# A state-space scan on four engines: the product of a state put between the halves of the next scan, a logarithm put between two decays, and TensorE's front work at the head of a state

## The chip, the cores and the metric

One Trainium2 chip, one core of it. The time is device microseconds of one launch, the median of the runs shown. The profile is that of one execution, taken by the hardware profiler; times inside it are microseconds from its first instruction.

## What is computed

Two layers over 16 sequences of 512 tokens with 128 features: linear attention and a mixture of experts, then a state-space layer (Mamba) and a second mixture of experts, each with a residual and a layer norm. The change touches the state-space layer alone:

```python
def _selective_ssm(x, x_proj_w, dt_proj_w, dt_proj_b, A_log, D):
    xp = x @ x_proj_w.T
    dt_raw = xp[..., :1]; B = xp[..., 1:17]; C = xp[..., 17:]
    dt = jax.nn.softplus(dt_raw @ dt_proj_w.T + dt_proj_b)      # 256 channels
    dA = jnp.exp(jnp.einsum('bld,dn->bldn', dt, -jnp.exp(A_log)))   # 16 states
    dBx = (dt * x)[..., None] * B[:, :, None, :]
    def step(h, inp):
        dA_t, dBx_t, C_t = inp
        h = dA_t * h + dBx_t
        return (h, jnp.einsum('bdn,bn->bd', h, C_t))
    ...
    return y + x * D
xz = x @ in_proj_w.T
xi, z = jnp.split(xz, 2, axis=-1)
xc = silu(causal_conv(xi, conv_w, conv_b))        # 4 taps
y = _selective_ssm(xc, ...) * silu(z)
x = layernorm(x + y @ out_proj_w.T)
```

## The kernel before

The state-space stage works on one sequence after another. The 256 channels are two halves `h` of 128 partitions; time runs along the free dimension (512). For each of the 16 states `n` of a sequence:

- ScalarE (`decay(s, n)`) writes exp(dt·A_n) of each half into `da_ps[h]`, one PSUM bank per half, so the decay of state n+1 can be written only when the scan of state n has read that half.
- GpSimd (`spread_u`) writes `dbx[n % 4]` = u·B_n for both halves in one instruction, two states ahead.
- VectorE runs one scan per half into `hst`, and, for the 12 states that are not in `ON_POOL = (1, 4, 7, 10)`, the product of the state with C_n (`prod`, both halves in one instruction of 1024 columns). C_n was spread over the partitions by TensorE (`spread_c` into `cb_ps[k % 2]`). For the 4 states in `ON_POOL` GpSimd does the product (`weigh_c`).
- TensorE adds the product into `y_ps` with an identity matrix (`add_state(s, n)`, two fp32 matmuls of 512 columns, each of two passes). `prod` has two buffers for VectorE's states.

The stage is software-pipelined over sequences. In one iteration `s` is the sequence that is scanned, `f` the next one, whose front is prepared (layer norm apply `x2`, transpose `x2T`, the convolution in two halves of ten passes each, `xc`, the projections, dt, u), `m` the one just scanned, which is finished (`gated(m)`: y2 = silu(z)·y; `skip_term(s)` puts x·D into `y_ps` once y2 has read it; `out_proj(m)`; layer norm statistics `stats_of` at state 3; `x3o` at state 5), and `ahead` the one after `f`, whose rows are loaded. Iterations -1, 0, 1 and 14, 15, 16 are written out; iterations 2 to 13 run in a hardware loop of six rounds with two iterations each.

The order on each engine is written out by hand, state by state; every engine is an in-order queue, and semaphores join them. In the kernel before, in one state n:

- VectorE: scan h0, scan h1, then `gated(m)` (n = 0), statistics (n = 3), `front(f, n)` (xc at 4 and 6, zs at 11 and 14), statistics of `ahead` (n = 14), and last the product of state n.
- TensorE: `add_state(m, 15)` (n = 0), `spread_c(s, n+1)`, `skip_term(s)` (n = 1), `add_state` of earlier states, `residual(m)` (n = 0), `front(f, n)`, and `out_proj(m)` (n = 1).
- ScalarE: both decays of state n+1, then `front(f, n)`; its Ln stands at n = 10. At n = 5 the four `x3o` follow the front.
- GpSimd: `scale_shift(m)` (n = 4), `spread_u(s, n+2)`, `weigh_c`, dt after this at n = 12, u at n = 13.

`s.at(per, k)` is the semaphore count that belongs to sequence s; inside the hardware loop it is worked out in registers.

Of the kernel before, what the change touches and what calls it, by code (L numbers as in the profile page):

```python
# [18 lines left out]
ALU = mybir.AluOpType  # L19
# [27 lines left out]
MAGIC = 12582912.0  # L47
TAKEN = -3.0e38
# [5 lines left out]
ND = NS - NP  # L54
# [65 lines left out]
def build(nc, t, out):  # L120

    ctx = ExitStack()
    with ctx:
# [477 lines left out]
        def _(gp):  # L601
# [136 lines left out]
            def iteration(f, s, m, ahead):  # L738
                for n in range(NS):
                    if m and n == 4:  # L740
                        scale_shift(rs2, nm2, mv2, m, m_mv, m_rs, x3_rdy)
                    if s and n < NS - AHEAD:
                        spread_u(s, n + AHEAD)
# [4 lines left out]
                    if f and n == 12:  # L748
                        gp.wait_ge(dtl_rdy, f.at(1, 1))
                        need(gp, da_rdy, f.at(NS * NH, -NS * NH))  # L750
                        need(gp, u_rdy, f.at(1, -1))
                        gp.tensor_tensor(dt_[f.par][:, :, :], dtr[:, :, :], dta[:, :, :], ALU.add).then_inc(dt_rdy, 1)
                    if f and n == 13:
                        gp.wait_ge(dt_rdy, f.at(1, 1))
                        gp.wait_ge(xc_rdy, f.at(NH, NH))
                        need(gp, dbx_rdy, f.at(NS, -NS))
                        gp.tensor_tensor(u[f.par][:, :, :], dt_[f.par][:, :, :], xc[f.par][:, :, :], ALU.mult).then_inc(u_rdy, 1)  # L757
# [47 lines left out]
        def _(act):  # L805
# [64 lines left out]
            def front(s, n):  # L870
                if n == 0:
                    act.wait_ge(f_rs, s.at(4, 4))
# [40 lines left out]
                if n == 10:  # L913
# [3 lines left out]
            def decay(s, n):  # L917
                if n == 0:
                    act.wait_ge(dt_rdy, s.at(1, 1))
                for h in range(NH):  # L920
                    need(act, scan_rdy, s.at(NS * NH, NH * (n - 1) + h + 1))
                    act.activation(da_ps[h][:, 1:SEQ], dt_[s.par][:, h, 1:SEQ], ACT.Exp, scale=aneg[:, h, n:n + 1]  # L922
                                   ).then_inc(da_rdy, 1)

            def iteration(f, s, m, ahead):
                for n in range(NS):
                    if s and n < NS - 1:
                        decay(s, n + 1)
                    if f and n == NS - 1:
                        decay(f, 0)  # L930
                    if f:
                        front(f, n)
                    if m and n == 5:
                        act.wait_ge(m_rs, m.at(4, 4))
# [71 lines left out]
        def _(pe):  # L1006
# [178 lines left out]
            def iteration(f, s, m, ahead):  # L1185
                for n in range(NS):
                    if m and n == 0:
                        add_state(m, NS - 1)
                    if s and n < NS - 1 and n + 1 not in ON_POOL:
# [542 lines left out]
```

## Time and profile before

| | us |
|---|---|
| median of 3 runs | 2022.53 (2022.27 to 2023.74) |
| the profiled execution's own time | 2023.91 |
| its span (first to last instruction) | 2022.2 |
| VectorE busy | 1401.4 |
| TensorE matmul busy | 1417.2 |
| GpSimd busy | 1289.4 |
| ScalarE busy | 946.0 |
| first and last scan of the stage | 547.4 and 1523.9 |

The stage holds 512 scans, 976 us from the first to the last. In the stretch 600 to 1500 us VectorE is busy 90% and GpSimd 89% of the time, TensorE some 80 to 89% of each 100 us, ScalarE some 52 to 63%. So no engine is far from full there, and the order in which the queues hand work to each other decides the length of an iteration.

### The profile page before, as it was taken

The page shows a single profiled execution, that of the slowest core. Times are in us where ns is not written, and L with a number is a line of the kernel's source. Part 1 is how long each engine was busy: PE and PEld are TensorE (multiplying, and loading weights), DVE is VectorE, ACT ScalarE, POOL GpSimd, SP SyncE. Part 2 cuts the span into 40 slices and gives each one's busy share as a digit, 9 for nine tenths or more (in the row PEclk, how much of TensorE's full clock was granted, in tenths as well). Part 3 has the DMA queues.
Part 4 walks back from the last instruction along what each step waited for, and adds up shares of the span by engine and source line. Part 5 has one row for each costly group of instructions (what it writes and reads, how often), then busy time and mean ns, then how long its engine had stood idle before and what let it go on. Part 6 is the DMA issues. An engine that isn't in the chain of part 4 may idle for free.

```text
span 2022.2 us, 22039 instructions
## 1 busy us (share of the span) xinstructions
PE 1417.2 (70%) x5321; PEld 841.6 (42%) x5321; DVE 1401.4 (69%) x2613; ACT 946.0 (47%) x1607; POOL 1289.4 (64%) x925
## 2 busy tenths in 40 slices
PE   4777500243589887889878899788876877999770
PEld 3566400132234433334333344333433656888660
DVE  3766595411299998998988989899993555355552
ACT  2433200010456555665556665566643445777550
POOL 2110200376399988998888988899880175666775
PEclk8989755555799999999999999999987889999885
DMA  5333326433331322332223312233113026899861
GB/s 144 111 103 114 102 43 181 103 42 43 119 112 57 116 83 111 121 106 68 78 111 121 114 60 79 110 121 116 59 57 96 12 78 187 264 264 275 237 179 51
DMA packets 215269, 229.96 MB, mean 114 GB/s; under 512 B 24457, under 2 KB 182217, under 8 KB 210761
## 3 DMA queue, kind: packets, MB, share of 16 engines
q1 hardware_dynamic: 192392, 203.28, 31.7%
q0 software_dynamic: 22784, 25.71, 6.3%
q14 instruction: 67, 0.54, 0.1%
q8 instruction: 26, 0.43, 0.1%
HBM read 168.37 MB, written 62.95 MB: 114 GB/s over the span
## 4 chain that ended last, share of the span: by engine, by line
PE 29%; DVE 21%; POOL 17%; issue 16%; SPq 6%; ACT 4%; DMA 4%; DVEq 1%; POOLq 0%; ACTq 0%
DVE hst L1487 10%; PE bank L1168 7%; POOL dbx L726 6%; POOL yg L787 4%; PE bank L1123 4%; SPq L459 3%; DMA wv<-packed_weights 2%; PE bank L1231 2%; PE bank L1033 2%; PE bank L1234 2%; PE bank L1245 1%; PE bank L1252 1%; PE bank L1253 1%; POOL xe L660 1%; DVE prod L1503 1%
## 5 line engine op out<-in xcount | busy, mean ns | idle before, releaser
L1487 DVE TENSOR_TENSOR_SCAN hst<-bank,dbx 128x512 f32<-128x512 f32 x512 | 592.1, 1206 | 53.2 <-ACT bank L922 38.4
L726 POOL TENSOR_TENSOR dbx<-u,ball 128x1024 f32<-128x1024 f32 x256 | 615.9, 2481 | 4.7 <-POOL u L757 2.8
L1168 PE MATMUL bank<-prod,ident 128*128 128x512 f32 x1024 | 505.7, 630 | 20.5 <-DVE prod L1503 16.7
L922 ACT ACTIVATE bank<-dt,aneg 128x511 f32<-128x511 f32 x512 | 347.9, 689 | 329.9 <-DVE hst L1487 329.6
L1168 PEld LDWEIGHTS bank<-prod,ident 128*128 128x128 f32 x1024 | 204.3, 202 | 255.4 <-issue 203.0
L1503 DVE TENSOR_TENSOR prod<-hst,bank 128x1024 f32<-128x1024 f32 x192 | 233.6, 1217 | 18.7 <-DVE hst L1487 13.2
L776 POOL DMA_INDIRECT sorted_rows<-x,row_of x128 | 123.5, 965 | 135.9 <-DVE past L1618 68.4
L735 POOL TENSOR_TENSOR prod<-hst,call 128x1024 f32<-128x1024 f32 x64 | 159.6, 2493 | 69.0 <-DVE hst L1487 68.9
L1152 PE MATMUL bank<-parts,sel_c 128*128 128x512 bf16 x192 | 75.3, 393 | 115.2 <-DVE prod L1503 114.6
L787 POOL DMA_INDIRECT yg<-expert_rows,row_of x128 | 128.8, 1006 | 38.0 <-issue 37.7
L621 POOL TENSOR_SCALAR rstd<-mv 128x4 f32<-128x4 f32 x16 | 3.7, 229 | 198.4 <-DVE mv L1307 198.4
L1123 PE MATMUL bank<-x2T,inc 128*128 128x512 f32 x256 | 116.9, 600 | 0.0
L1527 DVE SCALAR_TENSOR_TENSOR hg<-bank,wv,ha 128x256 f32<-128x256 f32 x96 | 42.1, 480 | 101.2 <-ACT ha L956 81.0
L1152 PEld LDWEIGHTS bank<-parts,sel_c 128*128 128x128 bf16 x192 | 18.6, 98 | 186.5 <-DVE prod L1503 145.3
L857 ACT ACTIVATE xeT<-bank 128x512 f32<-128x512 f32 x8 | 4.8, 597 | 191.4 <-PE bank L1083 191.4
L1077 PE MATMUL bank<-ident,idxf 32*128 32x32 f32 x1 | 0.3, 283 | 130.7 <-DVE idxf L1414 130.7
L657 POOL COPY ixg<-idx 128x4 uint32 (+1 forms) x8 | 2.1, 261 | 133.1 <-DVE idx L1416 133.1
L1252 PE MATMUL bank<-wv,hg 128*128 128x128 f32 x384 | 75.5, 279 | 3.7 <-ACT yu L978 3.4
L1123 PEld LDWEIGHTS bank<-x2T,inc 128*128 128x128 f32 x256 | 49.4, 193 | 63.0 <-issue 63.0
L1253 PE MATMUL bank<-wv,hgb 128*128 128x128 f32 x384 | 75.4, 279 | 0.0
L1252 PEld LDWEIGHTS bank<-wv,hg 128*128 128x128 f32 x384 | 63.0, 195 | 6.8 <-ACT yu L978 3.6
L668 POOL DMA_INDIRECT resid_rows<-ye,ixs x32 | 50.8, 1586 | 16.3 <-issue 13.7
(250 smaller groups left out, 2794.5 us busy)
## 6 DMA issues: line engine op xcount, KB each, us to landing
ball<-b_rows SPq DMA_DIRECT2D x32, 2048.0 KB, 7.2
wv<-packed_weights SPq DMA_DIRECT2D x96, 322.0 KB
call<-b_rows SPq DMA_DIRECT2D x16, 1024.0 KB, 9.6
xr<-sorted_rows SPq DMA_DIRECT2D x48, 256.0 KB
expert_rows<-yu SPq DMA_DIRECT2D x48, 256.0 KB
sorted_rows<-zero SPq DMA_DIRECT2D x2, 3584.0 KB
xg_rows<-xg SPq DMA_DIRECT2D x16, 320.0 KB, 2.6
xt<-in_x SPq DMA_DIRECT2D x16, 256.0 KB, 3.1
```

What stands on the lines that cost most here:

```text
L726: gp.tensor_tensor(dbx[n % NDB][:, :, :], u[s.par][:, :, :], ball[:, n:n + 1, :].to_broadcast([P, NH, SEQ]), ALU.mult).then_inc(dbx_rdy, 1)
L735: gp.tensor_tensor(prod[2][:, :, :], hst[2][:, :, :], call[:, k:k + 1, :].to_broadcast([P, NH, SEQ]), ALU.mult).then_inc(pprod_rdy, 1)
L776: gp.indirect_dma_start(xs_d[b][:, :], bass.IndirectOffsetOnAxis(row_of[:, c, k:k + 1], 0), x3[:, k, :], None).then_inc(sent[b], 16)
L787: gp.indirect_dma_start(yg[q % 2][:, k, c, :], None, y_d[b][:, :], bass.IndirectOffsetOnAxis(row_of[:, c, q * TT + k:q * TT + k + 1], 0)). ...
L922: act.activation(da_ps[h][:, 1:SEQ], dt_[s.par][:, h, 1:SEQ], ACT.Exp, scale=aneg[:, h, n:n + 1]).then_inc(da_rdy, 1)
L1123: last = mm(pb_ps[:, :], inc[:, k, tile(h)], x2T[:, k:k + SEQ], start=False, stop=(k == DCONV - 1))
L1152: mm(cb_ps[k % 2][:, :], sel_c[:, n, :], parts[s.par][:, :], start=True, stop=True).then_inc(cb_rdy, 1)
L1168: last = mm(y_ps[:, h, :], ident[:, :], from_[:, h, :], start=False, stop=(n == NS - 1), skip_group_check=True)
L1252: mm(yu_ps[:, tile(k)], hg[g % 2][:, tile(k)], w[:, W2A:W2B], start=True, stop=False)
L1253: last = mm(yu_ps[:, tile(k)], hgb[g % 2][:, tile(k)], w[:, W2B:BIAS], start=False, stop=True)
L1487: dve.tensor_tensor_scan(h_of[:, h, :], da_ps[h][:, :], dbx[n % NDB][:, h, :], 0.0, ALU.mult, ALU.add).then_inc(scan_rdy, 1)
L1503: tt(prod[k % 2][:, :, :], h_of[:, :, :], over_h(cb_ps[k % 2]), ALU.mult).then_inc(prod_rdy, 1)
```

## The change

- VectorE: the product of state n moves from the end of state n to between the two scans of state n+1 (`weigh(s, n-1)` after scan h0). The product of state 15 goes between the scans of state 0 of the next iteration, and with it `gated(m)` goes from state 0 to state 1.
- TensorE: `front(f, n)` moves to the head of the state, ahead of `spread_c`, `skip_term` and `add_state`, except at n = 4 and 6, where it stays at the end. `out_proj(m)` goes from the end of state 1 to the end of state 2, so behind the first half of the convolution, `front(f, 2)`.
- ScalarE: the front is placed after decay h1 as before, but at n = 8 and 11 between decay h0 and decay h1; the Ln goes from n = 10 to n = 11.
- GpSimd: dt and u go from the end of states 12 and 13 to the head of states 13 and 14.
- `RS = 4` names a constant that was a literal.

```diff
@@ GpSimd, iteration
+                    if f and n == 13:
+                        gp.wait_ge(dtl_rdy, f.at(1, 1))
...
+                        gp.tensor_tensor(dt_[f.par][:, :, :], dtr[:, :, :], dta[:, :, :], ALU.add).then_inc(dt_rdy, 1)
+                    if f and n == 14:
+                        gp.wait_ge(dt_rdy, f.at(1, 1))
...
+                        gp.tensor_tensor(u[f.par][:, :, :], dt_[f.par][:, :, :], xc[f.par][:, :, :], ALU.mult).then_inc(u_rdy, 1)
                     if s and n < NS - AHEAD:
                         spread_u(s, n + AHEAD)
                     if f and n >= NS - AHEAD:
                         spread_u(f, n + AHEAD - NS)
                     if s and n in ON_POOL:
                         weigh_c(s, n)
-                    if f and n == 12:
...
-                    if f and n == 13:
...
@@ ScalarE
-                if n == 10:
+                if n == 11:
                     act.wait_ge(dte_rdy, s.at(1, 1))
                     act.activation(dta[:, :, :], dta[:, :, :], ACT.Ln, bias=1.0).then_inc(dtl_rdy, 1)
...
             def iteration(f, s, m, ahead):
                 for n in range(NS):
-                    if s and n < NS - 1:
-                        decay(s, n + 1)
-                    if f and n == NS - 1:
-                        decay(f, 0)
-                    if f:
-                        front(f, n)
+                    for h in range(NH):
+                        if s and n < NS - 1:
+                            decay(s, n + 1, h)
+                        if f and n == NS - 1:
+                            decay(f, 0, h)
+                        if f and h == (n not in (8, 11)):
+                            front(f, n)
@@ TensorE, iteration
                     if m and n == 0:
                         add_state(m, NS - 1)
+                    if f and n not in (4, 6):
+                        front(f, n)
                     if s and n < NS - 1 and n + 1 not in ON_POOL:
                         spread_c(s, n + 1)
...
-                    if f:
+                    if f and n in (4, 6):
                         front(f, n)
-                    if m and n == 1:
+                    if m and n == 2:
                         out_proj(m)
@@ VectorE
+            def weigh(s, n):
+                k = place(n)
+                dve.wait_ge(scan_rdy, s.at(NS * NH, NH * (n + 1)))
+                dve.wait_ge(cb_rdy, s.at(ND, k + 1))
+                need(dve, y_mm, s.at(ND, k - 1))
+                tt(prod[k % 2][:, :, :], hst[k % 2][:, :, :], over_h(cb_ps[k % 2]), ALU.mult).then_inc(prod_rdy, 1)
...
-                        for h in range(NH):
+                    for h in range(NH):
+                        if s:
                             dve.wait_ge(da_rdy, s.at(NS * NH, NH * n + h + 1))
                             dve.tensor_tensor_scan(...)
-                    if m and n == 0:
+                        if m and n == 0 and h == 0:
+                            weigh(m, NS - 1)
+                        if s and n and h == 0 and n - 1 not in ON_POOL:
+                            weigh(s, n - 1)
+                    if m and n == 1:
                         gated(m)
                     if m and n == 3:
                         dve.wait_ge(op_mm, m.at(1, 1))
...
-                    if s and n not in ON_POOL:
...
-                        tt(prod[k % 2][:, :, :], h_of[:, :, :], over_h(cb_ps[k % 2]), ALU.mult).then_inc(prod_rdy, 1)
```

## Rows read from the trace of the kernel before

**Rows 1.** The page: products of VectorE, busy, mean ns, idle time before them.

```profile
L1503 DVE TENSOR_TENSOR prod<-hst,bank 128x1024 f32<-128x1024 f32 x192 | 233.6, 1217 | 18.7 <-DVE hst L1487 13.2
```

**Rows 2.** Waits of VectorE in one round, 912 to 1037.7 us: total, times, longest.

```profile
DVE hst L1487 <- issue: 2.3, 1, 2.3
DVE xc L1462 <- ACT tc L884: 2.2, 2, 1.8
```

**Rows 3.** Timeline of VectorE, one round of the loop: start, length, instruction, idle before.

```profile
915.27 2.34 DVE L1487 TENSOR_TENSOR_SCAN hst<-bank,dbx 128x512 f32<-128x512 f32 x2 [2.32 <-issue]
...
977.61 2.33 DVE L1487 TENSOR_TENSOR_SCAN hst<-bank,dbx 128x512 f32<-128x512 f32 x2
979.92 1.22 DVE L1473 TENSOR_TENSOR y<-zs,bank 128x1024 f32<-128x1024 f32 x1
981.06 1.21 DVE L1503 TENSOR_TENSOR prod<-hst,bank 128x1024 f32<-128x1024 f32 x1
982.20 4.56 DVE L1487 TENSOR_TENSOR_SCAN hst<-bank,dbx 128x512 f32<-128x512 f32 x4
986.95 1.22 DVE L1503 TENSOR_TENSOR prod<-hst,bank 128x1024 f32<-128x1024 f32 x1 [0.19 <-DVE hst L1487]
...
990.33 0.86 DVE L1303 BATCH_NORM_STATS2 st<-bank 128x6 f32<-128x128 f32 x4
...
1001.96 0.69 DVE L1462 SCALAR_TENSOR_TENSOR xc<-tc,bank 128x512 f32<-128x512 f32 x1 [0.38 <-ACT tc L884]
...
1022.09 2.34 DVE L1487 TENSOR_TENSOR_SCAN hst<-bank,dbx 128x512 f32<-128x512 f32 x2 [2.33 <-ACT bank L922]
...
1041.12 2.34 DVE L1487 TENSOR_TENSOR_SCAN hst<-bank,dbx 128x512 f32<-128x512 f32 x2 [2.35 <-issue]
```

**Rows 4.** Timeline of TensorE's matmuls, second iteration of that round.

```profile
981.20 1.98 PE L1157 MATMUL bank<-xc,dskip 128*128 128x512 f32 x4 [0.40 <-DVE y L1473]
983.02 1.88 PE L1168 MATMUL bank<-prod,ident 128*128 128x512 f32 x4
...
985.17 1.95 PE L1181 MATMUL bank<-w_outp,y 128*128 128x128 f32 x16
...
988.04 3.60 PE L1123 MATMUL bank<-x2T,inc 128*128 128x512 f32 x8
991.47 3.60 PE L1168 MATMUL bank<-prod,ident 128*128 128x512 f32 x8
...
1001.13 0.38 PE L1152 MATMUL bank<-parts,sel_c 128*128 128x512 bf16 x1
```

**Rows 5.** Timeline of TensorE's matmuls, first iteration of that round: the skip term.

```profile
918.77 3.20 PE L1157 MATMUL bank<-xc,dskip 128*128 128x512 f32 x4 [2.72 <-DVE y L1473]
```

**Rows 6.** A window of 1 us there: busy time per engine, granted clock, DMA.

```profile
921.00:922.00 1.00, 1.00 (x3) 0.48 (x2) 1.00 (x1) 0.69 (x1) 0.00 (x0) 0.50 0.00 0
```

**Rows 7.** Timeline of ScalarE, second iteration of that round.

```profile
1001.82 1.50 ACT L937 ACTIVATE x3o<-bank,nm,rs 128x128 f32<-128x128 f32 x4
...
1011.39 1.42 ACT L905 ACTIVATE dtr<-bank,w_dtb,w_dtw 128x512 f32<-128x512 f32 x2
...
1017.70 1.28 ACT L915 ACT_TABLE_LOAD   x1
1019.00 1.06 ACT L915 ACTIVATE dta<-dta 128x1024 f32<-128x1024 f32 x1
1020.07 1.28 ACT L922 ACT_TABLE_LOAD   x1
```

**Rows 8.** Timeline of GpSimd, second iteration of that round.

```profile
991.96 0.23 POOL L710 TENSOR_SCALAR rs<-mv 128x4 f32<-128x4 f32 x1 [0.29 <-DVE mv L1307]
```

**Rows 9.** Timeline of VectorE, iteration 1, which is written out ahead of the loop.

```profile
606.54 2.33 DVE L1487 TENSOR_TENSOR_SCAN hst<-bank,dbx 128x512 f32<-128x512 f32 x2
...
615.62 1.22 DVE L1503 TENSOR_TENSOR prod<-hst,bank 128x1024 f32<-128x1024 f32 x1
...
666.74 2.33 DVE L1487 TENSOR_TENSOR_SCAN hst<-bank,dbx 128x512 f32<-128x512 f32 x2
```

More of the change, by code:

```diff
@@ L47 @@
 MAGIC = 12582912.0
+RS = 4
 TAKEN = -3.0e38
@@ L747, in iteration @@
                         weigh_c(s, n)
-                    if f and n == 12:
[L749 to L752, printed above, removed]
-                    if f and n == 13:
[L754 to L757, printed above, removed]
                     if ahead and n == 6:
@@ L871, in front @@
                 if n == 0:
-                    act.wait_ge(f_rs, s.at(4, 4))
+                    act.wait_ge(f_rs, s.at(RS, RS))
                     need(act, res_mm, s.at(1, -1))
@@ L912, in front, with decay @@
                     act.activation(parts[s.par][64:P, :], pc_ps[64:P, :], ACT.Copy).then_inc(xmid_rdy, 1)
-                if n == 10:
+                if n == 11:
                     act.wait_ge(dte_rdy, s.at(1, 1))
                     act.activation(dta[:, :, :], dta[:, :, :], ACT.Ln, bias=1.0).then_inc(dtl_rdy, 1)
-            def decay(s, n):
+            def decay(s, n, h):
                 if n == 0:
                     act.wait_ge(dt_rdy, s.at(1, 1))
-                for h in range(NH):
-                    need(act, scan_rdy, s.at(NS * NH, NH * (n - 1) + h + 1))
-                    act.activation(da_ps[h][:, 1:SEQ], dt_[s.par][:, h, 1:SEQ], ACT.Exp, scale=aneg[:, h, n:n + 1]
-                                   ).then_inc(da_rdy, 1)
+                need(act, scan_rdy, s.at(NS * NH, NH * (n - 1) + h + 1))
+                act.activation(da_ps[h][:, 1:SEQ], dt_[s.par][:, h, 1:SEQ], ACT.Exp, scale=aneg[:, h, n:n + 1]
+                               ).then_inc(da_rdy, 1)
             def iteration(f, s, m, ahead):
                 for n in range(NS):
-                    if s and n < NS - 1:
-                        decay(s, n + 1)
-                    if f and n == NS - 1:
-                        decay(f, 0)
-                    if f:
-                        front(f, n)
+                    for h in range(NH):
[5 more added lines that the diff above has]
+                            front(f, n)
                     if m and n == 5:
-                        act.wait_ge(m_rs, m.at(4, 4))
+                        act.wait_ge(m_rs, m.at(RS, RS))
                         need(act, st_x3[m.par], m.half(16))
@@ L1452, in stats_ahead @@
                 dve.wait_ge(ld_s[s.par], s.half(16, 16))
-                need(dve, f_rs, s.at(4))
+                need(dve, f_rs, s.at(RS))
                 stats_of(rin[s.par], st1, mv1, s, f_mv)
@@ L1484, in iteration @@
                             need(dve, prod_rdy, s.at(ND, k - 1))
-                        for h in range(NH):
+                    for h in range(NH):
+                        if s:
                             dve.wait_ge(da_rdy, s.at(NS * NH, NH * n + h + 1))
@@ L1492, in iteration @@
                         dve.wait_ge(op_mm, m.at(1, 1))
-                        need(dve, m_rs, m.at(4))
+                        need(dve, m_rs, m.at(RS))
                         stats_of(blk4(pc_ps), st2, mv2, m, m_mv)
```

7 lines of the change are left out of this document (4 added, 3 removed).

## Prediction

> **What bounds the kernel now.** I read the page first: all the moved instructions are in the state-space stage, 547 to 1524 us, half of the span. Its groups say that VectorE's products wait 18.7 us in all, 13.2 of them for VectorE's own scan just ahead [rows 1]. Then the waits and the timelines of one round of the hardware loop (two sequences). The reader is to see that a round is 1041.12 - 915.27 = 125.85 us [rows 3], of which VectorE idles little: 2.3 us at the loop's jump and 2.2 us for tc (ahead of xc) [rows 2], one wait of 2.33 us per sequence for the decay that stands behind the Ln [rows 3], and 0.19 us ahead of most products [rows 1, 3]. The second sequence of the round is 1041.12 - 2.35 - 977.61 = 61.16 us, the first 62.34. VectorE's own work sets that, but not alone: from the skip term (981.20) to the end of the second half of the convolution (1001.13 plus the overlap of 0.15, so 1001.28) TensorE runs without a gap for 20.1 us [rows 4], and VectorE's xc arrives at its tc within 0.38 us of it [rows 3]. TensorE can start this run only when VectorE's y2 is done. So y2 -> skip term -> convolution -> xc is a second chain with no slack, and what delays y2 has to be paid.
>
> **Prices.** Start to start, back to back: a scan 1.12 us (four in 4.56 less the tail), a product or y2 1.14, the statistics of a block 1.32 (990.33 to the next product at 991.65), xc or zs 0.58 [rows 3]. TensorE at full clock: skip term 1.72 to 1.82, one `add_state` 1.72, half a convolution 4.3 (0.86 for the bias, 3.43 for the taps), `out_proj` 1.79, `spread_c` 0.22 [rows 4]. ScalarE: table load 1.28, Ln 1.06, table load 1.28; x3o 1.37 and two dtr 1.32 by their starts; a decay 0.69 [rows 7]. VectorE's own work in a full iteration is 32 x 1.12 + 12 x 1.14 + 1.14 + 2 x 1.32 + 4 x 0.58 = 55.6 us; the rest up to 61.2 is stalls.
>
> **GpSimd's edit: nothing.** Its queue had dbx14, dt, dbx15, u, dbx(f,0); it has dbx14, (state 13) dt, dbx15, (state 14) u, dbx(f,0). No instruction changes its neighbour, since no product of GpSimd stands at 12 to 14. `RS` is a name.
>
> **The product between the scans: a gain.** The next scan needs nothing of the product, and the product no longer stands right behind the scan that it reads. In the loop a product starts 2.53 us after two scans start where other work starts 2.26 after them, so 0.27 us each; 15 of a round's 24 products show it (13 put down to the scan, 2 to TensorE). That is 4.05 us a round, 24 us in six rounds. In written-out code the product shows no idle time ahead of it [rows 9] and the gain is 0.1 us each. The decays keep their cover: each has a scan and a product (2.26 us) between what frees its bank and the scan that needs it, as before.
> The Trainium skill speaks against this term: VectorE: DVE Perf Modes, The DRAIN you can't avoid, says that a semaphore between operations of that engine costs nothing extra. By the rule the sum below would be some 25 us higher; the rows, with the 0.19 us idle, are against it in the loop and near it in the written-out code.
>
> **y2 comes late: the loss.** Count from the first scan of an iteration, t = 0. Before, y2 starts at 2.3 and is read at 3.6 (977.61 to 981.20) [rows 3, 4]. After, ahead of it stand four scans and the products of states 15 and 0: 4 x 1.12 + 2 x 1.14 = 6.76, and y2 is ready at 7.96. Behind it on TensorE now stand: skip term 1.72, `add_state(0)` 1.72, first half of the convolution 4.3 (moved ahead of the other two), `spread_c(3)` 0.22, `out_proj` 1.79. So `out_proj` ends at 17.7, where before it ended at 9.4. VectorE's statistics at state 3 wait for it; VectorE gets there after y2 (over at 7.9), four scans and one product, at 7.9 + 4 x 1.12 + 1.14 = 13.5. Stall 4.3 us. What is queued behind the statistics: the scans and products of state 4 on, so everything. x2T does not add: x2 on ScalarE runs at 4.1 to 5.7, the transposes stand at the head of TensorE's state 1, x2T is there at 8.1, before 11.4 when the convolution wants it.
> Without the stall at the statistics the same chain would hit xc instead: y2 7.96 plus 19.4 of TensorE work (the 20.1 of the trace less transposes) plus tc 0.7 is 28.1, against 24.5 of VectorE's own work: 3.6 us late. The loss is thus 3.6 to 4.4, by either way.
> GpSimd too waits for those statistics (991.96, at 14.3) [rows 8]; now at 19.3. It idles some 5 us and then runs 43 us without a gap; by its rows it still has dbx(10) ready 0.9 us before scan 10 and passes dt, for which the later Ln is ready 2 us before, so I charge nothing; if that cover is gone it costs up to a us.
>
> **ScalarE's edits.** Four small sums by the same bookkeeping. (1) Ln: from the end of scan(10, h1), ScalarE runs decay 0.65, tz 0.5, parts 0.5, decay(12, h0) 0.65, table, Ln, table 3.62, decay(12, h1) 0.69 = 6.7 with its gaps; VectorE in the meantime has scans (11, h0), (11, h1), zs, (12, h0), product 11 = 5.1. Stall 1.8 instead of 2.33: gain 0.5. (2) State 5: tc of the late second half is at 28.4, then the four x3o stand ahead of decay(7, h0), which is ready at 30.3; xc is over at 29.4 and no product stands before scan(7, h0) any more: 0.95 lost. (3) State 8: xbc, parts and two dtr now stand ahead of decay(9, h1): scan(9, h0) waits 0.5 for the dta pair ahead of its decay, scan(9, h1) another 0.65: 1.15 lost. (4) The waits for tc that are seen today (2.2 a round) go, as xc is reached later.
>
> **Sum.** A loop iteration of 55.6 + 4.3 + 0.95 + 1.15 + 1.8 = 63.8 us. A round is 2 x 63.8 + 2.35 = 129.95, against 125.85: +4.1, six rounds +24.6. Written-out iterations: 1 is 60.2 us today (606.54 to 666.74) [rows 9], becomes 63.8: +3.6; 14 likewise +3.4; 0 has no y2 ahead of it and 15 no convolution: -1.3 and -0.6 from the Ln and the products. Total +29.7. Against the profiled execution's own 2023.9 (span 2022.2) that is 2053.6; against the median, 1.4 lower, 2052. I give 2053.
>
> **Bounds.** The jump: VectorE idles 2.35 us at it [rows 2, 3], since the product that ends the round is held back by the scan. Now a scan ends it, free to be queued earlier. I keep 2.35; at best the 1.1 us of one instruction are hidden, 7 us in all. The Trainium skill (Advanced Engine Details and Errata, Engine Queue Depths) gives VectorE a queue of 8, by which those 1.1 us would be hidden and the sum would be 2046, a case inside A; no row here shows the queue's depth. The clock: in the first iteration TensorE waited 2.72 us for y2 and the skip term took 3.20 instead of 1.98 at a granted clock of 0.50, the lower level of 1.2 GHz [rows 4 to 6]; skip and `add_state` together lost 1.9 us. Now TensorE has three gaps of 0.8 to 1.7 us before y2 with work between them; I take the full clock, 2.4 GHz, since gaps of that size left it so in the same round, and bound it by 1.9 us in 14 iterations, +27.
>
> **Rivals.**
> A. The forecast: y2's delay passes through TensorE. 2053. 0.66.
> B. The same, and TensorE meets y2 at the lower clock: 2053 + 27 = 2080. For it: the gap in [rows 5]. Against: transposes and the residual lie in the gap. 0.09.
> C. Faster: `out_proj` is done before 13.5, because TensorE's run behind y2 is shorter than I add up; that is what moving the front to the head is good for. Then the 4.3, and the 0.95 behind it, are gone: 58.5 us an iteration, 14 x 5.25 less, 1980. It turns where these two losses together (5.25) are smaller by 29.7 / 14 = 2.1 us an iteration. For it: VectorE's products wait for TensorE almost nowhere today. Against: the run of 20.1 us is gapless and every piece has a row. 0.13.
> D. The 0.27 us aren't won, since the register arithmetic of the waits stands elsewhere in the queue: 2053 + 25 = 2078; it is the rule of the skill cited above, for which the written-out code speaks. 0.07.
> E. The gains and the loss cancel within 0.2%, 4 us (about what a measurement of this kernel can tell from no change): 0.05.
>
> **The numbers.** Slower: A, B, D = 0.82. Same 0.05. Faster 0.13. The range goes from 2020, below which most of C lies, to 2080; the likeliest case alone 2040 to 2062.
>
> **What would show it.** VectorE's products inside the loop without the 0.19 us; the statistics of state 3 idle 4 us for `out_proj`; GpSimd's rs at state 4 idle 5 us; the skip term starting 8 us after the first scan; the wait behind the Ln on the second half of scan 12, 1.8 us; scan(7, h0) and both halves of scan 9 waiting for ScalarE; a round of 130 us; GpSimd's dt in its old place. I am wrong if TensorE's run behind y2 doesn't reach the statistics late, or if other work fills it.

## The result, and the profile after

The change makes the kernel slower. The median of eight runs is 2094.44 us (2091.34 to 2100.43), that of the kernel before on the same chip 2023.13 (2021.71 to 2025.77). The ratio is 1.0352, with a 95% interval of 1.0338 to 1.0366. The profiled execution took 2095.96 us (span 2094.1), against 2023.91 (2022.2). The forecast was 2053, with a range that ended at 2080: 41 us too low, and 14 us outside the range.

The stage, from its first scan to its last, went from 976.5 to 1053.0 us. That is 76.5 more; outside it 4.6 were won. The page's groups of VectorE's scans and products, the second answering to [rows 1]:

```profile
L1498 DVE TENSOR_TENSOR_SCAN hst<-bank,dbx 128x512 f32<-128x512 f32 x512 | 602.8, 1211 | 94.3 <-ACT bank L922 68.2
...
L1483 DVE TENSOR_TENSOR prod<-hst,bank 128x1024 f32<-128x1024 f32 x192 | 229.7, 1196 | 3.0 <-PE bank L1153 1.9
```

The wait of the product for its own scan is gone (13.2 us before, 18.7 idle in all, now 3.0). The scans pay for it. The waits of VectorE in iterations 2 to 13, the hardware loop, after (total, times, longest):

```profile
DVE st L1306 <- PE bank L1182: 57.3, 12, 6.2
DVE hst L1498 <- ACT bank L922: 56.7, 55, 2.2
DVE hst L1498 <- POOL dbx L727: 17.3, 10, 4.1
```

The same waits before, over the same twelve iterations:

```profile
DVE hst L1487 <- ACT bank L922: 30.2, 26, 2.3
DVE prod L1503 <- DVE hst L1487: 13.2, 69, 0.2
DVE hst L1487 <- issue: 9.1, 4, 2.3
DVE xc L1462 <- ACT tc L884: 7.3, 12, 1.8
```

The 57.3 us are the statistics that wait for `out_proj`, twelve times. They don't appear at all before. Of the 17.3 us that the view puts down to GpSimd's dbx, 15.4 stand at the loop's jump, where VectorE's own queue goes on only 0.30 us before the scan (last section). The timeline of VectorE, after, in the second iteration of a round; it answers to [rows 3], and its first scan is at 1008.61, t = 0 in what follows:

```profile
1015.33 1.20 DVE L1476 TENSOR_TENSOR y<-zs,bank 128x1024 f32<-128x1024 f32 x1
1017.63 3.45 DVE L1498 TENSOR_TENSOR_SCAN hst<-bank,dbx 128x512 f32<-128x512 f32 x3 [1.11 <-ACT bank L922]
...
1027.71 0.89 DVE L1306 BATCH_NORM_STATS2 st<-bank 128x6 f32<-128x128 f32 x4 [4.38 <-PE bank L1182]
...
1040.44 1.22 DVE L1498 TENSOR_TENSOR_SCAN hst<-bank,dbx 128x512 f32<-128x512 f32 x1 [1.08 <-ACT bank L922]
...
1046.61 1.22 DVE L1498 TENSOR_TENSOR_SCAN hst<-bank,dbx 128x512 f32<-128x512 f32 x1 [0.47 <-ACT bank L922]
...
1049.48 2.34 DVE L1498 TENSOR_TENSOR_SCAN hst<-bank,dbx 128x512 f32<-128x512 f32 x2 [0.54 <-ACT bank L922]
...
1060.90 2.34 DVE L1498 TENSOR_TENSOR_SCAN hst<-bank,dbx 128x512 f32<-128x512 f32 x2 [1.78 <-ACT bank L922]
```

Every wait of the forecast is there, at nearly its size. One is not of the forecast: 1.11 us ahead of scan(2, h0). TensorE in the same iteration, after, answering to [rows 4]:

```profile
1008.01 6.40 PE L1169 MATMUL bank<-prod,ident 128*128 128x512 f32 x8
1014.25 1.02 PE L1175 MATMUL bank<-x,ident 128*128 128x512 f32 x2
1017.07 0.66 PE L1114 MATMUL bank<-ident,x 128*128 128x128 f32 x4 [1.80 <-ACT x L876]
...
1017.78 1.88 PE L1158 MATMUL bank<-xc,dskip 128*128 128x512 f32 x4
...
1022.08 3.60 PE L1124 MATMUL bank<-x2T,inc 128*128 128x512 f32 x8
...
1025.72 1.95 PE L1182 MATMUL bank<-w_outp,y 128*128 128x128 f32 x16
```

The granted clock (the value before the last two) while the first of these lines ran:

```profile
1008.00:1010.00 2.00, 2.00 (x4) 0.95 (x3) 2.00 (x3) 0.85 (x2) 1.63 (x4) 0.50 1.05 389
1010.00:1012.00 2.00, 2.00 (x3) 0.69 (x3) 2.00 (x3) 0.53 (x1) 2.00 (x1) 0.50 0.24 65
```

And ScalarE, after, same iteration: `x2` of state 0, then the decays of state 2.

```profile
1015.37 1.65 ACT L876 ACTIVATE x<-rin,nm,rs 128x128 f32<-128x128 f32 x4 [2.60 <-PE bank L1175]
1016.93 1.28 ACT L922 ACTIVATE bank<-dt,aneg 128x511 f32<-128x511 f32 x2
```

The reader sees a chain that the forecast left out. The product of state 15 comes late, `residual(m)` stands behind its addition on TensorE, and `x2` on ScalarE may not overwrite its buffer before `residual(m)` has read it. So `x2` starts at t + 6.8 here. Behind it in ScalarE's queue are the decays of state 2, and scan(2, h0) waits. The transposes, now at the head of TensorE's state 1, wait 1.80 us for `x2`, and the skip term behind them starts at t + 9.2 although y2 was ready at t + 7.9.

How much this chain costs hangs on TensorE's clock. The eight passes at 1008.01 take 6.40 us where eight passes in [rows 4] take 3.60: much of them ran at a granted clock of 0.50, the lower level of 1.2 GHz, after TensorE had idled 3.22 us. In the loop's iterations 4, 6, 8, 10 and 12, each behind a jump, the four passes of the late addition take 3.78 us; `x2` starts at t + 7.2 to 7.9, the skip term at 9.6 to 10.4, and scan(2, h0) waits 1.5 to 2.2 us. In iterations 5, 9, 11 and 13 the addition takes 1.9 to 2.3 us; `x2` starts at 5.3 to 5.6, the skip term at 8.0, and the scan waits for nothing. ScalarE in iteration 5, whose first scan is at 871.99:

```profile
877.29 1.65 ACT L876 ACTIVATE x<-rin,nm,rs 128x128 f32<-128x128 f32 x4 [1.14 <-PE bank L1175]
```

Idle time of VectorE in iterations 2 to 13, by place, us; the last column is the forecast's, times its number of iterations:

```
place                          before   after   forecast for after
jump of the loop (5)            11.2    18.7    11.8
scan(2, h0)                       -     10.3      -
statistics of m, state 3          -     57.3    51.6
xc behind tc                     7.3      -       -
scan(7, h0)                       -     12.9    11.4
scan(9, h0), scan(9, h1)          -     12.1    13.8
scan(12), h0 before, h1 after   27.9    21.4    21.6
product behind its own scan     13.2      -       -
all                             71.5   138.4
```

The twelve iterations took 747.1 us before and 808.7 after.

### The profile page after: what moved, and what is told of

Read it like the earlier page. It is cut to its first block, busy times and chain, and to the rows that moved or that the text cites. A ratio compares the mean times of both kernels' runs of the same rounds, so it can differ in the third digit from the quotient of the medians.

```text
span 2094.1 us, 22036 instructions
## 1 busy us (share of the span) xinstructions
PE 1433.3 (68%) x5321; PEld 837.9 (40%) x5321; DVE 1394.3 (67%) x2613; ACT 938.2 (45%) x1607; POOL 1287.9 (62%) x925
## 4 chain that ended last, share of the span: by engine, by line
PE 30%; DVE 20%; issue 17%; POOL 11%; ACT 10%; SPq 6%; DMA 4%; DVEq 1%; POOLq 0%; ACTq 0%
PE bank L1169 6%; PE bank L1124 5%; DVE hst L1498 5%; DVE prod L1483 5%; SPq L460 3%; POOL yg L788 3%; DMA wv<-packed_weights 2%; ACT bank L922 2%; POOL dbx L727 2%; PE bank L1158 2%; PE bank L1034 1%; PE bank L1234 1%; PE bank L1182 1%; PE bank L1122 1%; DVE st L1306 1%
## 5 line engine op out<-in xcount | busy, mean ns | idle before, releaser
L1498 DVE TENSOR_TENSOR_SCAN hst<-bank,dbx 128x512 f32<-128x512 f32 x512 | 602.8, 1211 | 94.3 <-ACT bank L922 68.2
L727 POOL TENSOR_TENSOR dbx<-u,ball 128x1024 f32<-128x1024 f32 x256 | 608.9, 2433 | 4.7 <-POOL u L752 2.8
L1169 PE MATMUL bank<-prod,ident 128*128 128x512 f32 x1024 | 511.5, 636 | 34.2 <-DVE prod L1483 29.1
L736 POOL TENSOR_TENSOR prod<-hst,call 128x1024 f32<-128x1024 f32 x64 | 155.3, 2427 | 49.9 <-DVE hst L1498 49.9
L1537 DVE SCALAR_TENSOR_TENSOR hg<-bank,wv,ha 128x256 f32<-128x256 f32 x96 | 42.1, 479 | 98.5 <-ACT ha L957 70.9
L1153 PEld LDWEIGHTS bank<-parts,sel_c 128*128 128x128 bf16 x192 | 18.7, 97 | 185.0 <-DVE prod L1483 149.5
L711 POOL TENSOR_SCALAR rs<-mv 128x4 f32<-128x4 f32 x32 | 7.2, 226 | 120.2 <-DVE mv L1310 118.9
```

Of the source, the lines that this page charges most:

```text
L727: gp.tensor_tensor(dbx[n % NDB][:, :, :], u[s.par][:, :, :], ball[:, n:n + 1, :].to_broadcast([P, NH, SEQ]), ALU.mult).then_inc(dbx_rdy, 1)
L736: gp.tensor_tensor(prod[2][:, :, :], hst[2][:, :, :], call[:, k:k + 1, :].to_broadcast([P, NH, SEQ]), ALU.mult).then_inc(pprod_rdy, 1)
L1153: mm(cb_ps[k % 2][:, :], sel_c[:, n, :], parts[s.par][:, :], start=True, stop=True).then_inc(cb_rdy, 1)
L1169: last = mm(y_ps[:, h, :], ident[:, :], from_[:, h, :], start=False, stop=(n == NS - 1), skip_group_check=True)
L1498: dve.tensor_tensor_scan(h_of[:, h, :], da_ps[h][:, :], dbx[n % NDB][:, h, :], 0.0, ALU.mult, ALU.add).then_inc(scan_rdy, 1)
```

## Experiments

Two theories stood first. By theory 1 the loss is the late y2, made by the product of state 15 alone; the other 24 us are a gain to be kept. By theory 2 the loss is TensorE's new order. Two more came after the first four runs: the chain through `residual(m)` (theory 3), and that the product between the scans costs by itself, since it takes away the VectorE work under which ScalarE's front hid (theory 4).

**Engine by engine.** VectorE's part alone, put into the kernel before:

```diff
@@ VectorE, against the kernel before
+                        if m and n == 0 and h == 0:
+                            weigh(m, NS - 1)
+                        if s and n and h == 0 and n - 1 not in ON_POOL:
+                            weigh(s, n - 1)
-                    if m and n == 0:
+                    if m and n == 1:
                         gated(m)
```

> VectorE's part alone (product between the scans, product 15 and y2 deferred), the other engines as before. Theory 1 (the lateness of y2, passed through TensorE's run to xc, is the loss): the statistics wait 1 to 2 us for out_proj, xc waits 2 to 4 us more than before, and the kernel is slower than before, 2040 to 2065 us. Theory 2 (TensorE's new order is the loss: front ahead of the skip term, out_proj behind the convolution; y2's deferral fits in slack): faster than before by the products' gaps, 1995 to 2010 us.

Measured 2117.16 us, 1.0451 (1.0431 to 1.0472). The VectorE part alone costs 93.5 us, more than the whole change and more than either theory allowed (2040 to 2065, 1995 to 2010). So the other engines' parts together gain some 22 us. The change with TensorE's old order:

```diff
-                    if f and n not in (4, 6):
-                        front(f, n)
...
-                    if f and n in (4, 6):
+                    if f:
                         front(f, n)
-                    if m and n == 2:
+                    if m and n == 1:
                         out_proj(m)
```

> The changed kernel with TensorE's order as before the change. Theory 1: the wait at the statistics shrinks from 4.5 to about 1.5 us but the wait moves to xc, so most of the loss stays, 2045 to 2075 us. Theory 2: the loss goes, 1995 to 2015 us.

Measured 2090.21, 1.0323 (1.0305 to 1.0340). That is above theory 1's range (2045 to 2075) and far above theory 2's: TensorE's new order is not the loss. It is no gain either, as 1.0323 against 1.0352 shows; the intervals touch. The wait at the statistics is gone, but 36.3 us stand ahead of scan(3, h0) instead, up to 4.9 each, and xc waits 10.8. ScalarE there, TensorE's order undone:

```profile
1013.05 1.65 ACT L876 ACTIVATE x<-rin,nm,rs 128x128 f32<-128x128 f32 x4 [1.57 <-PE bank L1175]
...
1019.45 0.60 ACT L881 ACTIVATE x2T<-bank 128x512 f32<-128x512 f32 x1 [3.56 <-PE bank L1114]
1019.95 1.29 ACT L922 ACTIVATE bank<-dt,aneg 128x511 f32<-128x511 f32 x2
```

The decays of state 3 stand behind the copy of x2T, and that behind transposes that now come after the skip term. The late y2 is paid in either order. The change with ScalarE's old order:

```diff
-                if n == 11:
+                if n == 10:
                     act.wait_ge(dte_rdy, s.at(1, 1))
...
-                        if f and h == (n not in (8, 11)):
-                            front(f, n)
+                    if f:
+                        front(f, n)
```

> The changed kernel with ScalarE's order as before the change. Both theories: ScalarE's moves are small; scan 9 no longer waits for dtr (1.0 us an iteration back), the wait behind the Ln returns to about 2.3 us (0.5 lost): 2083 to 2095 us. If ScalarE's moves are a main part of the loss: below 2070 us.

Measured 2110.62, 1.0430 (1.0415 to 1.0448). ScalarE's part is worth 16 us, where 2083 to 2095 was expected and its moves were called small. Its trace has 41.5 us ahead of scan(12, h0) (3.46 each) where the change has 21.4 ahead of h1, and keeps the waits of scan(7, h0) and scan(9, h0) at 12.9 and 5.7 us. Only scan(9, h1), 6.4 us, goes. So of the costs that the forecast booked on ScalarE, that last one alone is ScalarE's.

**The product of state 15.** The change, with this product kept at the end of its state and y2 at state 0:

```diff
-                        if m and n == 0 and h == 0:
-                            weigh(m, NS - 1)
-                    if m and n == 1:
+                    if m and n == 0:
                         gated(m)
...
+                    if s and n == NS - 1:
+                        weigh(s, n)
```

> The changed kernel, but the product of state 15 at the end of state 15 and y2 in state 0, as before; all other moves kept. Theory 1: the loss goes with y2's deferral, the statistics wait about 1 us: 1995 to 2015 us, faster than before. Theory 2: the new order of TensorE still costs: out_proj stands behind the convolution, 2040 us or more.

Measured 2076.61, 1.0268 (1.0245 to 1.0291). It gives back 18 us, far less than theory 1 asked (1995 to 2015); theory 2, whose condition was 2040 or more, holds for an early y2. TensorE there, state 1:

```profile
940.34 0.65 PE L1114 MATMUL bank<-ident,x 128*128 128x128 f32 x4 [3.86 <-ACT x L876]
...
941.04 3.48 PE L1158 MATMUL bank<-xc,dskip 128*128 128x512 f32 x4
```

With y2 early, the transposes at the head of the state still hold the skip term until `x2` is there, and `out_proj` still stands behind the convolution: the statistics wait 51.2 us over the stage. The skip term starts 5.5 to 6.5 us after the first scan, for 3.5 to 4.7 in the kernel before, so TensorE's new order leaves little of the early y2.

**The chain that the forecast missed.** `residual(m)` ahead of the late addition:

```diff
                     if m and n == 0:
+                        residual(m)
                         add_state(m, NS - 1)
...
-                    if m and n == 0:
-                        residual(m)
```

> The changed kernel with TensorE's residual of the scanned sequence ahead of the addition of product 15, so that ScalarE's x2 no longer stands behind product 15. Theory 3 (what the forecast missed is the chain product 15 -> addition -> residual -> x2 -> transposes, which now stand ahead of the skip term): x2 starts 2 us or more earlier, the scan after y2 no longer waits for its decay (1.1 to 2.1 us an iteration) and the skip term starts at 8 instead of 9.2 to 9.7 us: 2060 to 2078 us. Rival (x2 waits for its decays anyway): no change, 2088 to 2098 us.

Measured 2089.14, 1.0325 (1.0305 to 1.0345). The mechanism shows. The wait ahead of scan(2, h0) falls from 10.3 us to nothing, and the skip term starts 7.97 us after the iteration's first scan (1003.48), where the forecast had it:

```profile
1009.27 0.66 PE L1114 MATMUL bank<-ident,x 128*128 128x128 f32 x4 [0.41 <-ACT x L876]
1011.45 1.98 PE L1158 MATMUL bank<-xc,dskip 128*128 128x512 f32 x4 [1.52 <-DVE y L1475]
```

The size was a miss: 5 us in the median, which lies in the rival's range (2088 to 2098) and not in theory 3's (2060 to 2078). In the profiled executions the loop is 9.3 us shorter (799.4 for 808.7). The statistics still wait 4.5 to 4.6 us in nine of the twelve iterations. In the other three the skip term takes 3.5 to 3.8 us instead of 1.98 and they wait 6.0 to 7.3 us, 60.1 in all. `out_proj(m)` ahead of the convolution:

```diff
+                    if m and n == 2:
+                        out_proj(m)
                     if f and n not in (4, 6):
                         front(f, n)
...
-                    if m and n == 2:
-                        out_proj(m)
```

> The changed kernel with out_proj ahead of the first half of the convolution in state 2. Theory 1 (TensorE's run behind y2 is one chain that hits either the statistics or xc): the wait at the statistics (4.4 to 4.7 us) goes nearly away and xc, or the decays behind the late x2T, wait 3 to 4 us instead; 2075 to 2095 us. Rival (only the place of out_proj is at fault): the wait goes and nothing takes its place, 2025 to 2040 us.

Measured 2085.24, 1.0304 (1.0284 to 1.0324). No wait at the statistics, and the range of theory 1 (2075 to 2095) is met; VectorE meets the same run of TensorE further on. Its timeline in this kernel:

```profile
1023.02 1.22 DVE L1483 TENSOR_TENSOR prod<-hst,bank 128x1024 f32<-128x1024 f32 x1 [1.87 <-remote]
...
1033.31 0.69 DVE L1465 SCALAR_TENSOR_TENSOR xc<-tc,bank 128x512 f32<-128x512 f32 x1 [1.75 <-ACT tc L885]
...
1035.29 1.22 DVE L1498 TENSOR_TENSOR_SCAN hst<-bank,dbx 128x512 f32<-128x512 f32 x1 [1.29 <-ACT bank L922]
```

The view names no releaser for the first, but the first half of the convolution ended at 1022.77, right ahead of it. By place in the loop these are 21.9, 21.0 and 15.5 us. The last was 12.9 without this edit, so 45.5 us have come for the 57.3 removed, and the loop is 12.2 us shorter in the profiled executions. That is in the main the forecast's own argument (xc 3.6 late "by either way"). Both edits together:

```diff
                     if m and n == 0:
+                        residual(m)
                         add_state(m, NS - 1)
+                    if m and n == 2:
+                        out_proj(m)
                     if f and n not in (4, 6):
                         front(f, n)
```

> The changed kernel with both repairs on TensorE, the residual ahead of the addition of product 15 and out_proj ahead of the convolution. If the chain behind the late y2 is the loss, as theory 1 has it, the waits only move: the statistics wait nearly nothing, product 3 and xc wait together 2 to 3 us, the scan after y2 nothing: 2068 to 2080 us. If the two places on TensorE were the loss: below 2050 us.

Measured 2088.32, 1.0350 (1.0323 to 1.0377), against a kernel before of 2020.49: no gain over either edit alone. That expectation (2068 to 2080) missed too. Its trace has the statistics waiting 10.4 us, in five iterations of the loop, and these are the five in which the skip term takes 3.5 to 3.8 us. One of them, behind 1.30 us of idle TensorE:

```profile
1144.31 3.48 PE L1158 MATMUL bank<-xc,dskip 128*128 128x512 f32 x4 [1.30 <-DVE y L1475]
```

**The product between the scans, without the late y2.** The kernel before, products 0 to 14 moved, that of 15 and y2 in their old places:

```diff
+                        if s and n and h == 0 and n - 1 not in ON_POOL:
+                            weigh(s, n - 1)
...
+                    if s and n == NS - 1:
+                        weigh(s, n)
```

> The kernel before with the products of states 0 to 14 between the next scans, that of state 15 and y2 where they were, other engines untouched. The forecast's price (0.27 us for each product that stood behind its scan, 24 us in all): 2000 to 2008 us. Theory 4 (the product was also what covered ScalarE's front at states 5, 8 and 10, and it now stands behind the scan that waits): the wait behind the Ln grows by the product's 1.1 to about 3.5 us, scan 7 waits 1.1 to 1.3, scan 9 about 0.5, less 2.0 of gaps: about +1 us an iteration, 2030 to 2045 us.

Measured 2067.36, 1.0204 (1.0175 to 1.0232): 44 us slower than before, where the forecast has a gain of 24. The direction is theory 4's, the size more than its 2030 to 2045. VectorE in this kernel:

```profile
1030.62 1.22 DVE L1496 TENSOR_TENSOR_SCAN hst<-bank,dbx 128x512 f32<-128x512 f32 x1 [1.29 <-ACT bank L923]
...
1050.00 1.22 DVE L1496 TENSOR_TENSOR_SCAN hst<-bank,dbx 128x512 f32<-128x512 f32 x1 [3.46 <-ACT bank L923]
```

3.46 against 2.33 in [rows 3], at the same decay behind the Ln. The difference is 1.13 us, one product. ScalarE's work of the front of state n starts once scan h1 of that state has freed a bank, and must be over, with the next decay, by scan h0 of state n+2. In between VectorE had two scans and the products of n and n+1; now it has two scans and the product of n alone. So the product of n+1 is lost as cover, unless it is one of GpSimd's four. At the Ln (n = 10) it was the only one. Where the front already filled that time, up to a product's length comes on top: Ln 41.5 us in the loop (27.9 before), scan(7, h0) 15.5 (1.9), xc 10.9 (7.3), scan(9, h0) 5.7, scan(3, h0) 7.2 (0.4). With the gaps ahead of the products gone, the loop is 34.8 us longer in the profiled executions (781.8 for 747.1).

The complement, the kernel before with product 15 and y2 late and the other products left alone:

```diff
+                        if m and n == 0 and h == 0:
+                            weigh(m, NS - 1)
-                    if m and n == 0:
+                    if m and n == 1:
                         gated(m)
```

> The kernel before with product 15 and y2 alone deferred into the next iteration, all other products at the end of their state, other engines as before. If the deferral and the other products' move cost separately (sum of the runs so far: 2117 - 2067 = 50 us for the deferral under TensorE's old order): 2065 to 2080 us, with a wait of 3 to 4 us at the first scan of state 3, where ScalarE's x2T copy stands ahead of the decay and waits for transposes behind the skip term. If the two losses overlap: below 2050 us.

Measured 2074.02, 1.0276 (1.0243 to 1.0309), 53.5 us slower, within the range for two separate losses. TensorE in this kernel, then ScalarE:

```profile
1005.22 3.58 PE L1158 MATMUL bank<-xc,dskip 128*128 128x512 f32 x4 [2.85 <-DVE y L1474]
...
1010.36 0.60 PE L1114 MATMUL bank<-ident,x 128*128 128x128 f32 x4
```

```profile
1010.99 0.60 ACT L881 ACTIVATE x2T<-bank 128x512 f32<-128x512 f32 x1 [5.91 <-PE bank L1114]
```

ScalarE idles 5.91 us ahead of a copy that the convolution wants only later, and the decays of state 3 stand behind it in its queue; in this iteration the skip term ahead of the transposes takes 3.58 us instead of 1.98. VectorE waits 21.0 us at scan(3, h0) and 21.9 at xc. The two halves, 44 and 53.5, add up to 97.5, and VectorE's part in one is 93.5. So they behave as two separate losses.

**What can be kept.** The kernel before, with the Ln alone put between the decays of state 12:

```diff
-                if n == 10:
+                if n == 11:
                     act.wait_ge(dte_rdy, s.at(1, 1))
...
+                        if f and h == (n != 11):
+                            front(f, n)
```

> The kernel before with the Ln alone moved, between the two decays of state 12. The forecast's price: the wait behind the Ln falls from 2.33 to 1.8 us in 15 iterations, 2014 to 2018 us. Rival: no difference, since TensorE's run to xc sets the iteration: 2021 to 2025 us.

Measured 2019.22, 0.9981 (0.9969 to 0.9993). The wait goes from 2.33 to 1.77 us, as priced, and the kernel is 4 us faster, a little less than the 2014 to 2018 expected. To it, five products between the scans, those far from a front by my reading:

```diff
+BETWEEN = (2, 5, 9, 12, 13)
...
+                        if s and h == 0 and n - 1 in BETWEEN:
+                            weigh(s, n - 1)
```

> The kernel before with two parts of the change: the Ln between the decays of state 12, and the product between the scans for states 2, 5, 9, 12 and 13 alone, where no front work of ScalarE stands behind the decays it covers; product 15 and y2 stay, TensorE's order stays. Theory 4: those gaps of 0.19 to 0.27 us go and no new wait comes: 2000 to 2010 us. Rival (the product between the scans always costs its cover): 2019 us or more, as with the Ln alone.

Measured 2029.07, 1.0026 (1.0013 to 1.0039). A miss (2000 to 2010 was expected), 10 us worse than the Ln alone. ScalarE and VectorE in this kernel show which cover I overlooked:

```profile
1014.13 1.42 ACT L907 ACTIVATE dtr<-bank,w_dtb,w_dtw 128x512 f32<-128x512 f32 x2
```

```profile
1016.15 1.22 DVE L1497 TENSOR_TENSOR_SCAN hst<-bank,dbx 128x512 f32<-128x512 f32 x1 [1.25 <-ACT bank L923]
```

With the product of state 9 moved, scan(10, h0) waits 1.25 us behind the dtr pair, 15.1 us in the loop. It is the case n+1 = 9 of the rule above; with the product of state 2 moved (n+1 = 2), scan(3, h0) waits 8.1 us for 0.4.

**The loop itself.** The 0.19 us and the jump exist only in the hardware loop, so each of four kernels was run with the loop's twelve iterations written out too:

```diff
-    for i in range(-1, 2):
+    for i in range(-1, NB + 1):
         iteration(q(i + 1), q(i), q(i - 1), q(i + 2))
-    with eng.Fori(0, NB // 2 - 2) as j:
...
```

> The kernel before with the six rounds of the hardware loop written out. If the jump costs the 2.35 us seen five times and the gap ahead of a product comes from the register arithmetic of its wait: 1998 to 2006 us. If the gap is the product's wait for its own scan, and only the jump goes: 2009 to 2013 us.

> The changed kernel with the loop written out. The jumps (18.7 us of idle VectorE) go; the chain product 15 -> residual -> x2 and the wait for out_proj stay: 2060 to 2078 us. If the jump and the register waits were the main loss: below 2040 us.

> The version pick with the loop written out. Gains add, less the gaps that both take: 1988 to 2000 us. If TensorE's run to xc or GpSimd bounds the iteration by then: no better than before_flat.

> The kernel before with the Ln between the decays of state 12 and the loop written out; no product moved. Gains add: 2001 less 0.5 us in 15 iterations, 1992 to 1997 us. If something else bounds the iteration by then: 1999 to 2003 us.

Measured, in that order: 2001.44 (0.9892, 0.9874 to 0.9910), 2066.74 (1.0212, 1.0194 to 1.0231), 2007.57 (0.9921, 0.9904 to 0.9938), 1992.01 (0.9859, 0.9840 to 0.9878). The last, the Ln's move and nothing else in the written-out kernel, is faster than both kernels. Written out, the change still costs 65 us. So the loop has little part in the loss: about 6 of 71 us. The third, `pick_flat`, missed its 1988 to 2000; the other three lie in their ranges. The kernel before, written out, VectorE:

```profile
1012.31 2.34 DVE L1482 TENSOR_TENSOR_SCAN hst<-bank,dbx 128x512 f32<-128x512 f32 x2 [2.42 <-ACT bank L917]
1014.68 1.22 DVE L1498 TENSOR_TENSOR prod<-hst,bank 128x1024 f32<-128x1024 f32 x1
```

The product starts 2.37 us after two scans, against 2.53 in the loop and 2.26 where nothing depends on the scan. Most of the gap is thus the loop's, where wait counts are worked out in registers; that these are the cause is likely, not isolated. The Trainium skill (VectorE: DVE Perf Modes, The DRAIN you can't avoid) says that the semaphore costs nothing extra; here the product that waits for its scan starts 0.11 us later written out, and 0.27 us later in the loop.

## Why the prediction was wrong

The direction was right, and the wait that the forecast put first is there (case A, slower, through TensorE's run behind y2). The size was 41 us short, from several terms.

- **"x2T does not add: x2 on ScalarE runs at 4.1 to 5.7", and "I take the full clock, 2.4 GHz".** These two steps failed together. The forecast counted ScalarE's decays ahead of `x2` and not its wait on `residual(m)`, which the front of the kernel has in one line (`need(act, res_mm, ...)`), and it priced TensorE's work ahead of y2 at the higher level. Where the late addition does run near it (iterations 5, 9, 11, 13), `x2` starts at 5.3 to 5.6 and the skip term at 8.0, as forecast, and scan(2, h0) doesn't wait. In six of the twelve iterations (4, 6, 7, 8, 10, 12) it takes 3.0 to 3.8 us, at a mean granted clock of 0.63 to 0.50: in the one shown (7) `x2` starts at 6.8, the skip term at 9.2 for 8.0, `out_proj` is over at 19.1 for 17.7. These six hold 10.1 of the 10.3 us that scan(2, h0) waits. In two others (5 and 13) the skip term itself takes 3.2 to 3.3 us, and the statistics wait 1.7 us more. Together that is some 13 us in the loop.
- **y2 at 6.76, ready at 7.96.** Right: 6.72 in the trace. Run of TensorE behind it: right at the higher clock level. The stall of 4.3 us at the statistics (17.7 less 13.5 is 4.2 by its own numbers): 4.4 to 4.5 in ten iterations of the loop. Where the skip term starts late, VectorE is late too: in the iteration shown the chain is 1.4 us longer and VectorE arrives 1.2 later, at t + 14.7. In two iterations it is 6.17, those with the slow skip term.
- **The product between the scans, "a gain" of 24 us.** Its own term is as priced (the 0.27 us are gone). But "the decays keep their cover" is wrong where a front stands ahead of the decay and the next state's product is VectorE's, and the part alone costs 44 us. In the sum this hurt less than it might, because the 0.95 us at scan(7, h0), 0.5 at scan(9, h0) and the Ln's 1.8 were worked out with the new VectorE order and booked under ScalarE; ScalarE's edits themselves gain 16 us.
- **GpSimd's edit: nothing.** Its queue holds the same instructions in the same order. Its rs waits 6.81 us for the statistics where about 5 was foretold.
- **The four ScalarE sums.** 1.78 for 1.8, 1.08 for 0.95, 0.47 and 0.54 for 0.5 and 0.65. Right.
- **The jump, kept at 2.35 us.** VectorE's branch (935.43) is reached ahead of the start of its last scan (937.29), and yet VectorE idles 3.3 to 4.1 us: 18.7 us for 11.2 in five jumps. The Trainium skill (Advanced Engine Details and Errata, Engine Queue Depths) gives VectorE a queue of 8, which would let the branch run ahead; the trace agrees on that, and no time came of it.
- **The sum.** Of the 42 us between the profiled execution (2095.96) and the forecast for it (2053.6), 5.7 are the base: I took one round of 125.85 us for six, while the twelve iterations before took 747.1 in all. 31.3 are in the loop beyond 63.8 us an iteration: scan(2, h0) 10.3, jumps 7, statistics 5.7, and 8.3 that no single wait holds. At each wait VectorE also loses an overlap of some 0.08 us with the instruction before it, which over some 80 waits makes up most of the 8.3 (an estimate from starts). 9.7 are in the written-out iterations, most of it in 0 and 15, which I took to gain (+2.3 and +4.0 instead of -1.3 and -0.6). Outside the stage 4.6 were won, which I can't explain. 5.7 + 31.3 + 9.7 - 4.6 = 42.1.
- **The rivals.** B, TensorE at the lower clock, had a chance of 0.09 and has a real part: some 13 us of the 27 it was priced at, in eight of twelve iterations, but in six of them on the late addition and not on the skip term. C did not come. D did not either: the 0.19 us are gone from the products in the loop, and the gain was spent elsewhere.

Still open: what all the repairs together would need. Those of single waits (the residual first, `out_proj` first, both) give 5, 9 and about nothing. The traces explain a part: the wait at the statistics comes back as 42.9 us at the product of state 3 and at xc, and with the residual out of the way TensorE runs the skip term at the lower clock in three (residual first) and five (both) of the twelve iterations. No run holds the clock fixed, so its share was read from traces and not tested by itself. The kernel that has early y2, early `x2T` and the old `out_proj` place together was not tried.

## What to carry to other kernels

When an instruction moves behind another on an in-order engine, list every queue that waits for its result and every buffer that its readers release, not only the chain that was bounding: here the residual, the `x2` buffer and the decays behind `x2` were three queues away. Price a piece of TensorE work that comes late, behind an idle stretch, at both clock levels that the trace shows, 1.9 and 3.8 us for one addition here. And count for each stall-free wait the other engine's work that covers it; a product moved one place later made the scan behind the Ln wait 1.13 us longer, for 0.27 us of gain a product. Edits to one engine at a time, on the kernel before and out of the kernel after, showed this in three runs.

## What the runs showed of the hardware

**A jump in a DMA burst.** The chain of waits, after, at the loop's jump (start, length, what); VectorE's branch at 935.43 is ahead of its last instructions:

```profile
935.43 0.06 DVEq L114
...
937.37 1.13 DVE hst L1498
938.50 3.79 issue
942.29 0.06 DVEq L114
```

Before, the branch is at 911.82:

```profile
911.82 0.06 DVEq L113
911.88 3.09 issue
914.97 0.06 DVEq L113
```

From branch to the next row: 3.15 us before, 6.86 after. Windows of 2 us, after (busy by engine, granted clock, DMA share, GB/s), then before:

```profile
938.00:940.00 2.00, 2.00 (x4) 0.48 (x2) 0.50 (x1) 0.69 (x1) 1.33 (x4) 0.64 0.94 320
940.00:942.00 2.00, 0.37 (x1) 0.00 (x0) 0.00 (x0) 0.00 (x0) 2.00 (x2) 0.50 0.06 12
```

```profile
910.00:912.00 2.00, 2.00 (x3) 0.76 (x3) 1.81 (x3) 1.12 (x2) 1.33 (x4) 0.50 1.04 358
912.00:914.00 2.00, 2.00 (x5) 0.52 (x4) 0.95 (x1) 0.26 (x1) 2.00 (x1) 0.86 0.04 11
```

Two instruction packets of 8 KB after the branch come at +0.06 and +1.03 us before and at +2.9 and +4.9 after, while the last packet of the loads for the next sequence comes at +0.5 and +6.2 (all times from the branch). Other looped kernels follow this. Branch to next row: 3.0 to 3.2 us in the kernel before, where the loads end by +1.1; 3.5 to 4.0 in two (`keep15`, `pick`) where they end at +1.5 to 2.0; 6.1 to 6.9 in two (after, `te_undone`) where they end at +6; 4.6 to 4.9 in `ve_only` (+1.9 to 2.2) and 5.8 to 6.2 in `defer15` (+3.2 to 4.0). So the end of the loads orders them, but doesn't set the time alone (3.8 and 4.7 us at +2). What stays nearly fixed is the end: in all ten jumps of the kernels before and after, the next row comes 1.9 to 2.2 us behind the start of the last packet ahead of it. In three of the five jumps before, the other packet comes up to 0.6 us ahead of the branch. The trace doesn't name the engine of these packets; that they are VectorE's is read from their place, and from ScalarE and GpSimd, which go on 0.3 us behind their own branches at the two jumps shown. The Trainium skill (Runtime: NRT & Kernel Launch, Instruction fetch mechanics) says that a taken branch whose target isn't in the window forces a DMA fetch before execution can go on; the trace agrees, with a packet behind the branch in each of the ten jumps. That the burst delays the fetch is read from these times and was not tested by itself.

**The clock after the jump.** At the same jump of the kernel after, TensorE idled 4.60 us and then ran the late addition, its four passes in 3.78 us for 1.88; the granted clock was 0.50 (1.2 GHz) in this window:

```profile
945.00:947.00 2.00, 2.00 (x3) 0.97 (x4) 2.00 (x2) 0.69 (x1) 0.00 (x0) 0.50 0.00 0
```

**Writing the loop out** gave 22 us (1.1%) in the kernel before, with nothing else changed.
